# Batch projections in two halves of eight heads, laid out block by block in SBUF, with the side work of the units placed anew

### What is the reference?

```python
def _L0_tok_ref(waveform, W, b, ln_gamma, ln_beta):
    ...
    h = jnp.einsum('bfr,hr->bfh', x, W) + b
    ...
    h = (h - mu) * jax.lax.rsqrt(var + LN_EPS) * ln_gamma + ln_beta
    return h * 0.5 * (1.0 + jax.lax.erf(h / jnp.sqrt(jnp.float32(2.0))))

def _L0_attn_ref(x, Wq, bq, Wk, bk, Wv, bv, Wo, bo):
    ...
    scores = jnp.einsum('bhqd,bhkd->bhqk', Q, K) * scale
    attn = jax.nn.softmax(scores, axis=-1)
    out = jnp.einsum('bhqk,bhkd->bhqd', attn, V)
    ...
    return out @ Wo.T + bo

h = _L0_tok_ref(x, ...)
h = h + _L0_attn_ref(_layernorm(h, axis=-1), ...)
h = h + _L0_ffn_ref(_layernorm(h, axis=-1), ...)
```

### Which lines change?

- **Halves.** `qk` piece `i` is now counted by half batch (eight heads), then chunk, then query or key. The first eight heads of a batch are projected in the batch before it, the other eight in the first five units of the batch itself. Each half has its own norm bound, flag and scale.
- **Layout.** One store per piece replaces four, into a scratch by pieces. The loads of whole groups are replaced by eight small loads per piece (`lay_out`), issued three periods after the piece's store; `QA` and `KA` hold all four groups. `zT` holds the whole batch.
- **Start.** Batch 0 projects six pieces ahead of the first unit where it did twelve, with whole 128-row products; the layer norm of the next chunk is taken while the current one is projected; the values of a chunk come one chunk later; the squares of the weights move to ScalarE, and the sums and scales in between the embedding's pieces.
- **Units.** The plan is new: most `qk` pieces start in period 17 and end in 23; the layer norms are in units 4 to 6, and the GELU burst is in unit 4, period 2 (it was unit 2, period 12).
- **Smaller.** The bias of the output is added tile by tile in place of four tiles at once. The values keep 17 columns per head in place of 32; `On` is gone (`Osb` is normalised in place); `oT` is a ring of four chunks; five pieces of the last output run in the last unit and seven behind it (four and eight before).

```diff
-    place(0, "out", (3, 3), (13, 4), (19, 5))
-    place(0, "tok", (9, 2))
-    place(1, "tok", (3, 3), (15, 4))
-    place(1, "out", (7, 6), (11, 7), (19, 8))
-    place(2, "tok", (3, 5))
-    place(2, "out", (9, 9), (13, 10), (19, 11))
-    place(3, "turn", (3, 0), (5, 1))
-    place(3, "qk", (7, 0), (15, 1))
-    place(4, "qk", (3, 2), (11, 3))
-    place(4, "val", (19, 0))
-    place(5, "val", (3, 1), (7, 2), (11, 3), (21, 4))
-    place(5, "turn", (15, 2), (17, 3))
-    place(5, "norm", (19, 0))
-    place(6, "qk", (3, 4), (11, 5))
-    place(6, "val", (19, 5))
-    place(7, "qk", (3, 6), (11, 7))
-    place(7, "val", (19, 6))
-    place(8, "val", (3, 7), (21, 8))
-    place(8, "turn", (7, 4), (9, 5))
-    place(8, "norm", (11, 1))
-    place(8, "qk", (13, 8))
-    place(9, "qk", (3, 9), (11, 10))
-    place(9, "val", (19, 9))
-    place(10, "qk", (3, 11))
-    place(10, "val", (11, 10), (15, 11))
-    place(10, "tok", (19, 0))
-    place(11, "norm", (3, 2))
-    place(11, "out", (5, 0), (11, 1), (15, 2))
-    place(11, "flag", (9, 0))
-    place(11, "tok", (19, 1))
+    place(0, "qk", (3, 6), (17, 7))
+    place(0, "out", (13, 3))
+    place(1, "norm", (3, 3))
+    place(1, "out", (5, 4), (13, 5))
+    place(1, "tok", (9, 2))
+    place(1, "qk", (17, 8))
+    place(2, "out", (5, 6), (13, 7))
+    place(2, "tok", (9, 3))
+    place(2, "qk", (17, 9))
+    place(3, "norm", (3, 4))
+    place(3, "tok", (5, 4), (13, 5))
+    place(3, "out", (9, 8))
+    place(3, "qk", (17, 10))
+    place(4, "out", (5, 9), (9, 10))
+    place(4, "qk", (17, 11))
+    place(5, "norm", (3, 5))
+    place(5, "turn", (5, 0), (7, 1))
+    place(5, "out", (9, 11))
+    place(5, "flag", (13, 1))
+    place(5, "val", (15, 0), (19, 1))
+    place(6, "turn", (3, 2), (5, 3))
+    place(6, "qk", (7, 0), (17, 1))
+    place(7, "norm", (3, 0))
+    place(7, "val", (5, 2), (13, 3))
+    place(7, "turn", (9, 4), (11, 5))
+    place(7, "qk", (17, 2))
+    place(8, "qk", (3, 3), (17, 4))
+    place(8, "val", (13, 4))
+    place(9, "norm", (3, 1))
+    place(9, "val", (5, 5), (9, 6), (13, 7))
+    place(9, "qk", (17, 5))
+    place(10, "norm", (3, 2))
+    place(10, "val", (5, 8), (11, 9), (15, 10), (19, 11))
+    place(10, "flag", (9, 0))
+    place(11, "tok", (3, 0), (11, 1))
+    place(11, "out", (7, 0), (15, 1), (19, 2))
     assert all(len(steps) < 1 + k % 2 for (u, k), steps in PLAN.items())
-    NORMS = {(2, 18): 0, (4, 2): 1, (6, 2): 2}
-    GELU = (2, 12)
+    NORMS = {(4, 12): 0, (5, 12): 1, (6, 8): 2}
+    GELU = (4, 2)
...
-        for j in range(4):
-            USE["qk", 0, 4 * k + j] = len(USE)
-        for j in range(4):
-            USE["val", 0, 4 * k + j] = len(USE)
+        for j in range(2):
+            USE["qk", 0, 2 * k + j] = len(USE)
+        if k:
+            for j in range(CT):
+                USE["val", 0, CT * (k - 1) + j] = len(USE)
     USE["norm", 0, NC - 1] = len(USE)
     USE["flag", 0, 0] = len(USE)
+    for i in range(NT - CT, NT):
+        USE["val", 0, i] = len(USE)
...
-        zT = sb("zT", [128, KC, QC])
-        HL = sb("HL", [128, 2 * KC, 2, QC], f16)
-        sq = sb("sq", [128, 2 * KC, QC], bf16)
-        QA = sb("QA", [128, 2, 2, S], f16)
-        KA = sb("KA", [128, 2, 2, S], f16)
-        Vst = sb("Vst", [T, 2, NT, H, 2 * HD])
+        zT = sb("zT", [128, KC, S])
+        HL = sb("HL", [128, 3, 2, QC], f16)
+        sq = sb("sq", [128, 2, QC], bf16)
+        QA = sb("QA", [128, NG, 2, S], f16)
+        KA = sb("KA", [128, NG, 2, S], f16)
+        Vst = sb("Vst", [T, 2, NT, H, HD + 1])
...
             def store_halves(b, i):
-                k, w, m = i // 4, (i % 4) // 2, i % 2
+                p = nth(b, i)
                 sp.wait_ge(s_free, at(s_free, USE["qk", b, i] + 1))
-                for half_, blocks in ((0, (0, 2) if w == 0 else (0, 1)), (1, (1, 3) if w == 0 else (2, 3))):
-                    for blk in blocks:
-                        dst = qk_s[b, w, 8 * m:8 * m + 8, blk * HD:(blk + 1) * HD, k * QC:(k + 1) * QC]
-                        sp.dma_start(dst, HL[:, i % 4, half_, :]).then_inc(s_st, 16)
-
-            def load_group(G):
-                b, g = G // NG, G % NG
-                if G >= 1:
-                    sp.wait_ge(s_ld, at(s_ld, 64 * G))
-                if G >= 2:
-                    sp.wait_ge(s_sc, at(s_sc, WIN * NC * (G - 1)))
-                if g == 0:
-                    sp.wait_ge(s_st, at(s_st, 16 * 16 * NC * (b + 1)))
-                for w, dst in ((0, QA), (1, KA)):
-                    for par in range(2):
-                        src = qk_s[b, w, 4 * g + par:4 * g + 4:2, :, :]
-                        sp.dma_start(dst[64 * par:64 * par + 64, G % 2, :, :], src.rearrange("i r q -> r i q"))\
+                sp.dma_start(qk_s[b, i, :, :, :], HL[:, p % 3, :, :]).then_inc(s_st[p % 3], 16)
+
+
+
+            def lay_out(b, i):
+                p, k, w, m = nth(b, i), chunk_of(i), i % 2, i // (2 * NC)
+                dst = KA if w else QA
+                sp.wait_ge(s_st[p % 3], at(s_st[p % 3], 16 * (p // 3 + 1)))
+                if p >= 4 * NC or second[0]:
+                    sp.wait_ge(s_sc, at(s_sc, max(0, WIN * NC * 2 * (p // (2 * NC) - 1))))
+                for par in range(2):
+                    for blk in range(4):
+                        to, half_ = 64 * par + HD * blk, blk // 2 if w else blk % 2
+                        src = qk_s[b, i, :, half_, :].rearrange("(a two r) q -> two r a q", two=2, r=HD)
+                        sp.dma_start(dst[to:to + HD, 2 * m:2 * m + 2, :, k * QC:(k + 1) * QC], src[par])\
                           .then_inc(s_ld, 16)
...
-                for i in range(4 * NC):
+                for i in range(2 * NC):
                     store_halves(0, i)
-                load_group(0)
+                    if i > 0:
+                        lay_out(0, i - 1)
+                lay_out(0, 2 * NC - 1)
+                stored = []
                 for n in range(B * NU):
                     b, u = n // NU, n % NU
                     for k in range(WIN):
+                        if stored and stored[0][0] == WIN * n + k:
+                            lay_out(*stored.pop(0)[1:])
...
+                            if u in (1, 3, 6) and b > 0:
+                                store_out(b - 1, u // 2 if u < 6 else 2)
                         for what, pb, i, step, last in pieces(b, u, k):
                             if what == "qk" and last:
                                 store_halves(pb, i)
+                                stored.append((WIN * n + k + 3, pb, i))
...
-            def squares(b, k):
-                pool.wait_ge(s_free, at(s_free, USE["qk", b, 4 * k + 3] + 1))
-                if b * NC + k > 0:
-                    pool.wait_ge(s_nm, at(s_nm, b * NC + k))
-                pool.tensor_tensor(sq[:, :, :], HL[:, :, 0, :], HL[:, :, 0, :], ALU.mult).then_inc(s_sq, 1)
+                for e in range(k * CT, k * CT + CT):
+                    h = Hs[:, hslot(b, e), :]
+                    ins = pool.tensor_tensor(h, h, b_o[:, :], ALU.add)
+                ins.then_inc(s_hb, 1)
+
+            def squares(b, i):
+                p = nth(b, i)
+                pool.wait_ge(s_free, at(s_free, USE["qk", b, i] + 1))
+                if p >= 2:
+                    pool.wait_ge(s_nm, at(s_nm, p // 2))
+                pool.tensor_tensor(sq[:, p % 2, :], HL[:, p % 3, 0, :], HL[:, p % 3, 0, :], ALU.mult).then_inc(s_sq, 1)
...
+            act.wait_ge(s_wqk, 16 * 10)
+            act.activation(flat[:, 0:4 * D], w_qk[:, :, :, :].rearrange("p c w d -> p (c w d)"), ACT.Square)
+            act.activation(flat[:, 6 * D:8 * D], flat[:, 4 * D:6 * D], ACT.Square).then_inc(s_wsq, 1)
...
+                        if u % (2 * NC) == 0:
+                            hb = 2 * b + u // (2 * NC)
+                            act.wait_ge(s_flag, at(s_flag, hb + 1))
+                            act.reg_load(scl, (unscale[0:1, 1:2] if second[0] else scale[0:1, hb:hb + 1]).bitcast(i32))
...
             def take_sums(n):
                 if n > 0:
-                    dve.wait_ge(s_on, at(s_on, n))
+                    dve.wait_ge(s_os, at(s_os, 64 * n))
...
+                    if i == 1 and not second[0]:
+                        scales_top()
+                    if i == 2 and not second[0]:
+                        scales()
                 dve.wait_ge(s_wv, 48)
+                norm_stats(0, 0)
+                norm_apply(0, 0)
                 for k in range(NC):
-                    norm_stats(0, k)
-                    norm_apply(0, k)
                     for j in range(2):
                         take_turn(0, 2 * k + j)
+                    if k + 1 < NC:
+                        norm_stats(0, k + 1)
                     if k:
                         take_norm(0, k - 1)
-                    for j in range(4):
-                        take_qk(0, 4 * k + j)
-                    for j in range(4):
-                        take_val(0, 4 * k + j)
```

(186 more changed lines are left out.)

120 lines of the change are left out of this document (56 added, 64 removed).

### Where does the old version spend its time?

The page is one execution under the profiler, slowest core; times in us unless marked ns, Lnnn a source line. Parts: engine busy times, 40 slices in busy tenths (PEclk is TensorE's granted clock), DMA queues, the critical chain, the costliest instruction groups (busy, mean ns, idle before and its releaser), DMA issues.

```text
span 2414.7 us, 123554 instructions
## 1 busy us (share of the span) xinstructions
PE 2093.9 (87%) x57132; PEld 921.6 (38%) x57132; DVE 967.1 (40%) x2171; ACT 2145.6 (89%) x2332; POOL 369.4 (15%) x495
## 2 busy tenths in 40 slices
PE   4668999889997999979999899988999799988885
PEld 1322444334443444434443344434444344432223
DVE  6433334543255333543345433553335533332114
ACT  0069999989998999989999899999999899999993
POOL 2210101220022110211012110221102210110003
PEclk8889999999999999999999999999999999999998
DMA  2222222221222322122321223123211122212101
GB/s 57 78 52 57 63 68 61 47 78 46 68 51 52 78 68 57 33 56 70 78 62 42 59 61 78 43 60 76 68 48 41 45 75 73 66 44 52 35 9 35
DMA packets 110255, 138.46 MB, mean 57 GB/s; under 512 B 32299, under 2 KB 89706, under 8 KB 109730
## 3 DMA queue, kind: packets, MB, share of 16 engines
q1 hardware_dynamic: 107194, 128.64, 21.2%
q10 hardware_dynamic: 2536, 1.83, 0.3%
HBM read 55.16 MB, written 61.44 MB: 48 GB/s over the span
## 4 chain that ended last, share of the span: by engine, by line
PE 49%; ACT 30%; DVE 8%; issue 8%; DVEq 2%; POOL 2%; DMA 1%; SPq 0%; POOLq 0%; ACTq 0%
ACT prob L503 29%; PE PS L928 21%; PE PS L898 13%; PE PS L846 8%; DVE HL L584 2%; DVE HL L582 2%; PE PS L858 2%; PE PS L873 2%; PE PS L832 1%; DVE On L644 1%; PE PS L823 1%; DVEq L652 1%; DVE z L564 0%; DVE Hs L540 0%; POOL rs L384 0%
## 5 line engine op out<-in xcount | busy, mean ns | idle before, releaser
L503 ACT ACTIVATE prob<-PS 125x1000 f32<-125x1000 f32 x2304 | 2102.3, 1057 | 200.9 <-PE PS L898 194.0
L928 PE MATMUL PS<-prob,Vst 64*32 64x500 f32 (+1 forms) x18432 | 1214.8, 585 | 8.3 <-issue 5.2
L898 PE MATMUL PS<-QA,KA 64*32 64x500 f16 (+1 forms) x18432 | 963.5, 379 | 150.9 <-ACT prob L503 136.4
L898 PEld LDWEIGHTS PS<-QA,KA 64*32 64x32 f16 (+1 forms) x18432 | 285.6, 90 | 1041.7 <-ACT prob L503 970.5
L928 PEld LDWEIGHTS PS<-prob,Vst 64*32 64x32 f32 (+1 forms) x18432 | 366.9, 106 | 46.1 <-issue 15.4
L846 PE MATMUL PS<-zT,w_qk 64*32 64x250 f32 x6144 | 246.3, 381 | 21.5 <-DVE HL L584 15.2
L582 DVE TENSOR_SCALAR HL<-PS,b_qk 128x500 f16<-128x500 f32 x96 | 70.9, 739 | 362.5 <-PE PS L846 341.1
L397 POOL TENSOR_TENSOR sq<-HL 128x2000 bf16<-128x2000 f16 x24 | 84.5, 3520 | 718.1 <-DVE HL L584 718.1
L858 PE MATMUL PS<-w_v,zT 64*32 64x128 f32 (+1 forms) x6144 | 136.7, 271 | 42.7 <-DVE HL L584 18.3
L630 DVE COPY Osb<-PS 128x500 f32<-128x500 f32 x96 | 65.1, 678 | 245.5 <-PE PS L928 245.3
L404 POOL TENSOR_TENSOR Y<-Hs,be_ln 125x256 f32<-125x256 f32 x96 | 70.3, 732 | 550.7 <-DVE Hs L651 543.4
(11 more groups left out here) (78 smaller groups left out, 887.3 us busy)
## 6 DMA issues: line engine op xcount, KB each, us to landing
qk_halves_scratch<-HL SPq DMA_DIRECT2D x384, 125.0 KB
QA<-qk_halves_scratch SPq DMA_DIRECT2D x64, 375.0 KB
KA<-qk_halves_scratch SPq DMA_DIRECT2D x64, 375.0 KB
oT<-On SPq DMA_DIRECT2D x384, 31.2 KB
out<-Y SPq DMA_DIRECT2D x24, 500.0 KB
X<-in_x SPq DMA_DIRECT2D x16, 234.4 KB
thin<-Osb SPq DMA_DIRECT2D x96, 7.8 KB
Den<-thin SPq DMA_DIRECT2D x96, 7.8 KB
```

Of the source, the lines that this page charges most:

```text
L503: act.activation(prob[0:T, 2 * (w % 6):2 * (w % 6) + 2, :], PS[0:T, 2 * (w % 2):2 * (w % 2) + 2, 0:QC], ACT.Exp, scale=scl)\
L898: last = pe.matmul(PS[lo:hi, bank, 0:QC], KA[rows, G % 2, h // 2, t * T + lo:t * T + hi], QA[rows, G % 2, h // 2, c * QC:(c + 1) * QC], st ...
L928: last = pe.matmul(PS[lo:lo + 2 * HD, bank + r, 0:QC], Vst[rows, b % 2, t, g * HG + j, :], prob[rows, (HG * t + j) % 12, :], start=(t == 0 ...
```

### How fast was the old version?

| | before |
|---|---|
| median of 3 runs | 2430.32 us (2424.12 to 2434.16) |
| profiled execution: time, span | 2416.48 us, 2414.7 us |
| mean granted TensorE clock | 0.972 of full speed |
| busy PE, ACT, DVE, POOL | 87%, 89%, 40%, 15% |
| ScalarE exponentials (L503) | 2304, busy 2102.3 us, 200.9 us idle ahead of them, 194.0 of that ended by scores (L898) |
| the chain that ended last | PE 49%, ACT 30%, DVE 8%, issue 8% |
| DMA | 138.46 MB, mean 57 GB/s |

### What did the forecast say?

ScalarE was taken as the limit in the units (2102 us busy of 2415), idle for the first 140 us. Start -49, units +3 and end -2 us gave -48 us: 2382 us, 8 times in 10 between 2354 and 2406.

### Did it help?

The kernel now needs 3.1% less time.

The changed kernel takes 2353.82 us (median of 4 runs, 2351.71 to 2361.47) against 2432.24 us before (median of 4): ratio 0.9689, 95% interval 0.9656 to 0.9722. The medians are 78 us apart; by the ratio it is 76 us, 3.1%, where 48 us had been forecast. The profiled execution took 2361.47 us, its span is 2359.7 us at a mean clock of 0.966. The single profiled pair is only 55 us apart, as the profiled execution of before (2416.48 us) was faster than all its timed ones and that of after the slowest of its four.

What follows compares the result with a forecast made beforehand.

Steps and rivals of the forecast that it cites:

- The prediction's sum for the start: Start, before the first scores: -8 us, -38 us and -3 us, together -49 us.
- The first term: Start, from the sums of the weights to the first normalised chunk: most of 12.5 us runs beside the embedding, -8 us.
- the last: Start, store and loads behind the last projection: 23.6 us becomes about 21 us, -3 us.
- The step that failed: Units: pieces of batches 0 and 7 take 28 further steps in free odd periods, +3 us; moving the GELU burst changes nothing.
- The moved half of batch 0: Units of batches 0 and 7: 28 further steps in free odd periods, +3 us.
- no change: GELU burst in the units: it stays, with idle ScalarE and fallen clock (0.87); moving it changes nothing.
- The strongest rival: Units: SyncE's store wait and eight loads delay the softmax gather, over 0.6 us in 96 units, 2440 us; no separate chance.
- Its first half: Units: SyncE waits for a store, then issues eight loads, some 5 us, ahead of the gather of the softmax sums.
- The end: Behind the last product at 2378 us: one output piece less, -2 us.

### Why was the prediction right in its direction and too small?

**The main cause is the shorter start, 51.8 us of some 76.** Before the change the first scores came at 140.6 us, after it at 88.8 us. Batch 0 needs six projections ahead of its first unit where it needed twelve. With the other six put back ahead of the first unit, still as whole products, the first exponential came 27.2 us later and the kernel took 2377.0 us against 2353.8; part of that is SyncE, which then has 96 small loads to issue ahead of the first unit, and TensorE waits 11.7 us for the last of them where it waits 7.6 us in the changed kernel. With only the whole 128-row products turned back into four steps of 64 rows, it came 9.7 us later and the kernel took 2367.0 us. With the order of before as well (the sums of the weights behind the embedding, each layer norm ahead of its projections) and all twelve projections in steps, it came 64.4 us later; the 27.5 us beyond the two single parts are that order and the steps of the six further projections, not told apart.

**The prediction's sum for the start held.** It had said -8 us up to the first normalised chunk, -38 us from there to the last projection and -3 us for the store and the loads; the traces show -5.8, -39.6 and -6.5 us, 52 us where 49 had been forecast. The first term was 2 us too large, and the last 3.5 us too small. Of the latter some 2.6 us (an estimate: sixteen issues) come from the issue of a load, which took 0.47 us here and not the 0.63 us of the store's issues before.

**The step that failed is that the units would give nothing, and would take 3 us for the moved pieces.** The prediction took the odd periods for free wherever a piece is put, and said of the burst that moving it changes nothing. With a start as long as before's (its first exponential even 13 to 14 us later) under the new units, the kernel took 2413.4 us against 2433.5. From the first to the last exponential it then took 2223 us, against 2236 and 2254 us in the two profiles of the kernel before. Per full batch the units other than the one with the GELU burst and the one behind it took 224.8 us where they had taken 226.5 and 227.2 us.

The cause that was tried is where a projection ends. Side pieces of one unit share one pair of PSUM banks (the memory that TensorE writes its products to). A projection is read out by VectorE in two passes of 0.74 us, and a piece that starts two periods behind its last step finds the bank held: TensorE waits 0.4 us, and the exponentials come some 0.45 us later. The old plan did that 77 times, eleven in each of seven batches, for 33.5 us of TensorE's waiting; the changed kernel has no such wait. The new plan ends most projections in the last odd period of a unit, and the next unit uses the other pair. With two such projections moved from period 17 back to period 11, in two of twelve units, the units took 1.0 us more each, TensorE's waits for that second pass were back (30, 14.2 us in all), and the kernel took 2367.6 us, within the forecast of this experiment, though the intervals of the two times overlap. The two units took 13.4 us more over all batches, 0.45 us a wait; at that rate the 77 waits of the old plan cost some 34 us (an estimate). Not all of it was won: a piece right behind the embedding (`tok`) waits for its read-out in the same way, and such waits rose from 15.8 us (18 times) to 37.3 us (39 times) in the units. The Trainium skill, Perfetto Trace Analysis, section Optimizing Tensor Performance, says that independent groups of matmuls should rotate through different PSUM banks, so that one is read out while the next is computed. By that rule the new places gain and the trace agrees, at 0.45 us a stall; the prediction had not applied it.

**The moved half of batch 0 cost 6.3 us in its units and 1.6 us in the last batch**, by the kernel with all projections ahead, where +3 us had been forecast.

**The change gave back most of what its units could gain.** In period 12 of the sixth unit VectorE takes a layer norm, 4.8 us with GpSimd's root in it (500.5 to 505.2 us in the trace), and the flag of period 13 must wait for it in its bank. TensorE stood there 5.1 us, ScalarE 5.5 us, and the granted clock was 0.71 of full speed in the mean from 500 to 510 us. With that layer norm moved from period 12 to 18 and nothing else, the kernel took 2312.9 us in place of 2353.8: 41 us, in seven batches. The two units around the burst took 57.9 us together in the changed kernel and 57.3 and 59.2 us before, so "no change" was about right there for the wrong reason: a loss behind the old burst went and this one came. Without the collision the pair took 51.1 us.

**The strongest rival did not come.** It had SyncE block the gather of the softmax sums with waits and eight issues, and 2440 us. Its first half is in the trace: SyncE stood 111.7 us (69 times) for stores ahead of the small loads, and VectorE waited 171.4 us for the two loads of the gather where it had waited 102.0 us. It did not reach TensorE: its waits for VectorE's read-outs of the values and of the attended rows fell from 20.0 to 14.4 us.

**The end gained nothing**, where -2 us had been forecast: from the end of the last exponential to the end of the span it took 36.4 us before and 36.6 us after. One output piece less stood ahead of the wait for the last attended rows, and the wait grew by as much: TensorE stood 7.3 us for them before and 9.1 us after.

**The narrower values changed little.** They were not tried alone. A load of 17 columns took 93 ns where 32 took 106, and the product itself 587 ns where it took 585. The Trainium skill, TensorE: Matmul & The Clock Gate, section LDWEIGHTS (loading the stationary operand), has the load's time go with the number of columns, at P/1.2 ns; an estimate by it is 12.5 ns less for 15 columns fewer, and the trace agrees with 13 ns. It does not agree with the durations themselves, which the same formula puts at 14 and 27 ns (estimates), and there the measured ones stand.

What stays open: two profiles of the kernel before differ by 18 us in the sum of their units, so a single pair of traces does not give the units' share to better than that. What the smaller stores, the narrower values and the moved burst each did to the units was not tried alone.

### What carries over to other kernels?

Work in a start in which nothing is hidden is dear: six projections cost 27 us there and 8 us in the units. Ask which part of it the first unit truly needs. In a packed schedule "the engine has room in that slot" is not enough: look who reads the piece out, how long, and whether the next piece wants the same bank; put pieces with a slow read-out last before the banks change. And before moving a long operation of an in-order engine, list the short ones behind it that free something: here 5 us of layer norm ahead of a 0.2 us copy cost 41 us.

### What did the runs show of the hardware?

A stand of ScalarE and TensorE of 5 us cost more than itself: 5.5 us of waiting, and from 504 to 511 us of the trace a granted clock of 0.51 in the mean, the lower of TensorE's two levels, 1.2 GHz (the sixth unit lost 7.9 us in all). The two profiles of one unchanged kernel differ mostly in such a stretch: 57.3 and 59.2 us for the pair of units around the burst, while the other ten together agree within 0.7 us. And the smaller loads have a price that showed where they crowd: SyncE needs 0.47 us per issue, and 96 of them in the start became the limit.
